# Two track steps behind each P V, paused rows, a gate product of its own and earlier maxima in a two-layer attention kernel

**Trace summary.** The page is one execution under the profiler, slowest core; times in us unless marked ns, Lnnn a source line. Parts: engine busy times, 40 slices in busy tenths (PEclk is TensorE's granted clock), DMA queues, the critical chain, the costliest instruction groups (busy, mean ns, idle before and its releaser), DMA issues. The chain is left out here.

```text
span 2125.7 us, 33711 instructions
## 1 busy us (share of the span) xinstructions
PE 1959.1 (92%) x12890; PEld 766.7 (36%) x12890; DVE 1559.6 (73%) x2908; ACT 1289.4 (61%) x2406; POOL 533.0 (25%) x406
## 2 busy tenths in 40 slices
PE   5799898998989999899997998899999999999996
PEld 3333323332323343443533533223335334334335
DVE  4777798798967749468365476798995996897805
ACT  1156686575745767756765554556874784686760
POOL 1135894651132301022021243212001101102001
PEclk8699999999989999999999999899999999999998
DMA  6833423422153302023024254211020010000000
GB/s 149 166 87 99 132 86 86 103 69 49 30 127 70 79 4 59 16 54 86 3 80 88 54 133 106 67 48 33 7 50 3 14 30 20 14 6 16 4 17 22
DMA packets 96249, 125.61 MB, mean 59 GB/s; under 512 B 25261, under 2 KB 80926, under 8 KB 90958
## 3 DMA queue, kind: packets, MB, share of 16 engines
q1 hardware_dynamic: 93774, 122.84, 24.5%
q10 hardware_dynamic: 2304, 0.53, 0.1%
HBM read 88.90 MB, written 24.74 MB: 53 GB/s over the span
## 5 line engine op out<-in xcount | busy, mean ns | idle before, releaser
L1732 ACT ACTIVATE PT<-ps 128x512 f32<-128x512 f32 (+1 forms) x2112 | 1106.7, 603 | 621.5 <-PE ps L1517 606.7
L1815 DVE TENSOR_REDUCE mx<-ps 128x1 f32<-128x512 f32 x2048 | 1279.2, 680 | 184.0 <-PE ps L1538 180.7
L1517 PE MATMUL ps<-QS,KS 51*128 51x512 bf16 (+3 forms) x4224 | 809.1, 385 | 29.1 <-DMA QS<-mr 11.7
L1538 PE MATMUL ps<-KS,QS 49*128 49x512 bf16 x2048 | 698.1, 391 | 54.9 <-DVE mx L1815 37.3
L1564 PE MATMUL ps<-PT,Vt 128*32 128x512 f32 (+1 forms) x4224 | 576.4, 617 | 0.3 <-ACT Oe L1748 0.3
L1538 PEld LDWEIGHTS ps<-KS,QS 49*128 49x128 bf16 x2048 | 183.7, 95 | 591.4 <-ACT PT L1732 270.7
L1517 PEld LDWEIGHTS ps<-QS,KS 51*128 51x128 bf16 (+3 forms) x4224 | 238.2, 96 | 288.4 <-issue 36.2
L2086 POOL TENSOR_TENSOR OD<-ON,OD 128x1024 f32<-128x1024 f32 x15 | 35.3, 2354 | 507.4 <-DMA OD<-scr_r 507.4
L1564 PEld LDWEIGHTS ps<-PT,Vt 128*32 128x32 f32 (+1 forms) x4224 | 84.0, 109 | 148.3 <-issue 138.4
L1671 PE MATMUL ps<-big 128*128 128x256 f32 x512 | 121.4, 398 | 9.9 <-ACT PT L1732 7.1
L1659 PE MATMUL ps<-XT,big 128*128 128x256 f32 x512 | 123.0, 391 | 1.8 <-DVE XT L1866 1.8
(11 more groups left out here) (110 smaller groups left out, 1082.2 us busy)
## 6 DMA issues: line engine op xcount, KB each, us to landing
scr<-S SPq DMA_DIRECT2D x27, 768.0 KB, 3.7
big<-in_mask_1x1xSxS_ik SPq DMA_DIRECT2D x16, 1024.0 KB, 5.5
QS<-scr SPq DMA_DIRECT2D x32, 384.0 KB, 9.4
KS<-scr SPq DMA_DIRECT2D x24, 384.0 KB, 8.6
QS<-scr SPq DMA_DIRECT2D x32, 256.0 KB, 6.7
ON<-Oe SPq DMA_DIRECT2D x256, 32.0 KB, 2.0
OD<-scr_r SPq DMA_DIRECT2D x32, 256.0 KB
KS<-scr SPq DMA_DIRECT2D x24, 256.0 KB, 4.9
```

The costliest lines, as they stand in the source:

```text
L1517: z = eng.matmul(ps[0:w, it.bank[1 - j], :], KS[lo:hi, part, pr, col:col + w], QS[lo:hi, part, u.qs, pr, :], start=part == 0, stop=part == ...
L1538: return eng.matmul(mbank(it)[:, 0:w], QS[lo:lo + MR, 0, u.qs, pr, 128 * it.tq:128 * it.tq + 128], KS[lo:lo + MR, 0, pr, it.lo:it.hi], sta ...
L1732: eng.activation(PT[0:w, it.pt * 4 + 2 * it.pp + 1 - k, :], ps[0:w, it.bank[k], :], ACT.Exp, scale=0.25).then_inc(S["exp_done"], 1)
L1815: eng.tensor_reduce(out=mx[:, u.b, c, it.i:it.i + 1], in_=mbank(it)[:, 0:it.hi - it.lo], axis=AX.X, op=ALU.max).then_inc(S["max_done"], 1)
```

**Timings so far.**

| what | before |
|---|---|
| median of 3 runs | 2138.08 us (2132.88 to 2138.11) |
| profiled execution: its own time, its span | 2127.64 us, 2125.7 us |
| TensorE busy (matmul) | 1959.1 us, 92% |
| VectorE busy | 1559.6 us, 73% |
| ScalarE busy | 1289.4 us, 61% |
| GpSimd busy | 533.0 us, 25% |
| mean granted TensorE clock | 0.957 |

**Reference program.**

```
x0 = x0 + g * mha(mod(ln(x0)))          # L0, and the same for x1
x  = x  + g * cross(x0 <-> x1)          # each half's queries on the other's keys
x  = x  + g * mlp(mod(ln(x)))
a  = softmax(where(mask == 0, -1e9, q @ k.T / sqrt(16))) @ v    # L1
x  = ln(x + a @ ow + ob)
x  = ln(x + softmax(q @ kc.T / sqrt(16)) @ vc @ ow + ob)        # 1601 context rows
x  = ln(x + relu(x @ w1 + b1) @ w2 + b2)
```

**Change tried.** Five edits of the planner. `bg_step` is called twice behind a step that has a P V, and not behind the others. `work` isn't stepped while moves are pending in `later` and the denominators of a chunk are on their way (`norms` holds 3 of 4 entries). The product of bias and gate becomes an item of its own on GpSimd, listed 12 steps after the load of the bias. The maxima of units ahead of a unit over twice as long open 3, 2 and 1 steps earlier. Held query rows are moved 2 steps after a unit of four key tiles, where it was 9.

```diff
--- before.py
+++ after.py
@@ -29,6 +29,8 @@
 QK = [f"L1_xattn_{p}_{k}" for p in ("sa", "ca") for k in ("qw", "kw", "qb", "kb")]
 
 LEAD = 9
+EARLY = 3
+MSA = 2
 FIN = 1
 MOVE = 9
 SPLIT = (2, 3, 3)
@@ -643,11 +645,16 @@
 
         def gate_bias(g, b):
             it = item("gate_bias")
-            it.g, it.gbi, it.src, it.free, it.mod = g, g % 2, b, mark.get(("gb_free", g % 2)), n["mod_done"]
+            it.g, it.gbi, it.src, it.free = g, g % 2, b, mark.get(("gb_free", g % 2))
             dma(it, f"gb_in{g % 2}", 2)
-            it.done = up(f"gb_done{g % 2}")
-            for r in range(2):
-                mark["gb", (g % 2, r)] = (f"gb_done{g % 2}", it.done)
+
+            def mul(of=it):
+                it = item("gate_mul")
+                it.g, it.gbi, it.landed, it.mod = g, g % 2, of.landed, n["mod_done"]
+                it.done = up(f"gb_done{g % 2}")
+                for r in range(2):
+                    mark["gb", (g % 2, r)] = (f"gb_done{g % 2}", it.done)
+            slow.append([12, mul])
 
         def plain_bias(gbi, b):
             it = item("plain_bias")
@@ -780,7 +787,8 @@
                     norms.pop(0)[1]()
                     nsince[0] = 0
             ends_track.step()
-            work.step()
+            if not (later and norms and len(norms) % 4 == 3):
+                work.step()
 
         def bg_until(k):
 
@@ -820,6 +828,10 @@
             size = [2 * len(ph.kts(c)) for ph, c, _, _ in every]
             begin = [sum(size[:i]) for i in range(total)]
             opens = [0] + [max(begin[k - 1] + 1, begin[k - 1] + size[k - 1] - LEAD) for k in range(1, total)]
+            for k in range(4, total):
+                if size[k] > 2 * size[k - 1]:
+                    for b in range(1, 4):
+                        opens[k - b] -= EARLY * (4 - b) // 3
             k, left, m, step, lo = (1, list(begun), len(begun), 0, 0) if begun else (0, [], 0, 0, 0)
             span = opens[1]
             for i, (ph, c, qs, hg) in enumerate(seq):
@@ -861,7 +873,9 @@
                     fin_step(False, after is not None)
                     if side and step % 3 == 2:
                         side.pop(0)()
-                    bg_step()
+                    if after is not None:
+                        bg_step()
+                        bg_step()
                 if k == i + 1:
                     while left:
                         for g in left.pop(0):
@@ -875,7 +889,7 @@
                     if hg == 3:
                         taken[qs] = False
                         if qs in held_rows:
-                            slow.append([MOVE, held_rows.pop(qs)])
+                            slow.append([MOVE if len(ph.kts(c)) > 4 else MSA, held_rows.pop(qs)])
                         ph.post(c, qs)
             unit0[0] += len(seq)
             if beyond:
@@ -2110,7 +2124,7 @@
                         q.wait_ge(S["aff_mul"], it.mul)
                         eng.tensor_tensor(xs, xs, G[:, it.gl, 1:2, :].to_broadcast([P, 4, D]), ALU.add).then_inc(
                             S[f"x_done{it.c}"], 1)
-                elif it.kind == "gate_bias":
+                elif it.kind == "gate_mul":
                     q.wait_ge(S[f"gb_in{it.gbi}"], it.landed)
                     q.wait_ge(S["mod_done"], it.mod)
                     eng.tensor_tensor(GBt[:, it.gbi], GBt[:, it.gbi], G[:, it.g, :, :], ALU.mult).then_inc(
```

**Outcome.** Change in run time: -0.81%.

| what | before | after |
|---|---|---|
| median (runs) | 2137.56 us (4) | 2116.68 us (4; 2109.75 to 2118.79) |
| ratio, 95% interval | | 0.9919 (0.9893 to 0.9945) |
| profiled execution: its own time, its span | 2127.64 us, 2125.7 us | 2109.75 us, 2107.9 us |
| TensorE busy, idle in the span | 1959.1 us, 166.6 us | 1949.4 us, 158.5 us |
| mean granted TensorE clock | 0.957 | 0.967 |

The kernel became faster by 0.8%. Run again beside the kernel before on one chip, the same changed kernel took 2116.01 us, ratio 0.9916 (0.9893 to 0.9939).

A forecast was written before the change was run, and what follows sets the result against it. TensorE was taken as the bound, busy 1959.1 of 2125.7 us. Gains of 9, 10 and 2 us (21 us) less a 9 us cost gave net 12 us: from 2138 to 2126 us, range 2103 to 2149 us.

The forecast's parts named there:

- Two steps at once as a cost of 9 us: Second track step reads a bank just filled; TensorE waits for ScalarE, 1.2 us at a quarter of about 30 chunks: 9 us lost.
- A quarter of the wait for row maxima, 9 us: TensorE's 37.3 us wait until VectorE's maxima free a bank: earlier maxima and closer score steps take a quarter, 9 us.
- Half of the 20 us of waits for outputs and fetched query rows, 10 us: TensorE's waits of 10.3 and 9.7 us: sooner row moves and no projection work while denominators travel save 10 us.
- 2 us for the gate product: On GpSimd, the gate product no longer holds the queue until its bias lands: 2 us gained.

**Why the prediction was right on the direction and short on the size.**

The time fell as forecast, by 0.81%: from 2137.56 to 2116.68 us, 21 us by the medians and 17 us by the ratio of the runs, where 12 us were forecast. The main cause is the two track steps behind each P V. Without them the other four edits gave nothing (0.9998 of the time before, 0.9919 and 0.9916 with them). The traces show two ways in which they work. Two pieces of L0's MLP that apply its activation (GELU) stand side by side between steps of attention, which need the exponential; so ScalarE changes its table less often and loads one 32 times instead of 48, at 1.28 us each; TensorE's wait for such a piece falls from 8.5 to 1.3 us, and the ten units beside that MLP take 349.7 instead of 360.2 us. And an output projection that is ready fills a wait for a DMA in the ninth unit, 25.0 instead of 31.3 us. The two stretches hold 16.8 of the 17.8 us by which the profiled spans differ. That the table loads are what counts in the first stretch is read from the traces; no run kept the pairs and took the shared loads away. But the eight profiles with the pairs have 32 loads and 267.6 to 273.0 us for units 24 to 31, the two without have 48 loads and 276.2 and 277.6 us.

The pairs alone made the kernel faster by 0.26% only, because stops remain or are new. The pause of the projection track and the gate product apart remove some of them: without the pause the full change stands at 0.9965, without the gate product apart at 0.9953. The shares don't add.

**Two steps at once as a cost of 9 us: the step that failed.** The prediction had TensorE wait for ScalarE between transposes and the projection behind them. That cost is real and smaller: the idle time before projections that read the transposed tile rose from 3.7 to 8.0 us. What it left out are the two gains above: the table loads, which it had nowhere, and what a piece behind P V can fill. In the ninth unit the first scores wait for a DMA with the row maxima; with the output projection ahead of them the wait of 4.80 us became 0.26 us. With the pairs moved to the steps without a P V the whole gain was gone (0.9994). In that kernel the table loads were shared as well, and the ninth unit lost most of its gain (29.8 us); the larger loss came elsewhere, in two waits of about 10 us for VectorE in L1, where it had a layer norm step at the head of its queue that waited 10.91 and 11.44 us for GpSimd.

**A quarter of the wait for row maxima, 9 us: wrong.** That wait grew from 37.3 to 48.2 us, and without the early maxima the kernel was as fast (0.9904, interval 0.9865 to 0.9944). Two of the five edits, early maxima and sooner row moves, did nothing that could be measured; with or without the second the order of work was the same.

**Half of the 20 us of waits for outputs and fetched query rows, 10 us: the size came out, not for the reason given.** Without the pause the kernel lost 0.5%, some 10 us. Of the 9.7 us for query rows, 9.5 us are one wait at 37 us in the head of the kernel, which the prediction itself had set aside; it is still there after the change. The wait for normalised outputs (9.3 us in one piece before, 11.1 us without the pause) fell to 1.9 and 2.6 us in the two profiles of the changed kernel, because the load of the denominators was queued ahead of three moves of key rows instead of behind them. But a wait for query rows took its place (3.9 and 6.2 us), and the total for such rows rose from 9.7 to 13.4 us. The traces show about 2 us of the 10 at this place and 5 us at another, where the denominators' load was queued behind a reload of x; the second loss was absent in another kernel with the same order. The rest isn't accounted for.

**2 us for the gate product: too small, and the wrong place.** Putting it back cost 0.35%, some 7 us. In the kernel before GpSimd stood only 0.88 us for the bias of the MLP, with the layer norm's factor already made, and TensorE had no wait there. With the pairs GpSimd stood for 7.99 us: the layer norm's factor waited behind it, VectorE waited for that with the row maxima behind, and TensorE lost 3.04 us where it otherwise lost 1.34. That stop and the half clock behind it made one unit 38.0 us long instead of 34.4; it is a cost of the pairs that the prediction left out, and this edit takes it back. With the unit behind it that is 5.1 us (83.2 against 78.1); the rest of the 7 us isn't accounted for.

**The clock was no term of the sum.** TensorE's idle time fell by 8.1 us only, but its time at the half clock fell by 41 us (181.5 to 140.4 us). Matmuls of the output projection follow each other after 0.427 us at the half clock and 0.216 us at the full one, so by that factor it is worth up to 21 us (an estimate). In 26 executions of the kernel before, time and mean granted clock went together with a correlation of -0.90, 1.87 us for each 0.001. By the places where it came about it is no second gain but the form that most of the gain took. Some of it is chance: the two profiled executions of the same changed kernel had 140.4 and 159.6 us at the half clock in all; in units 2 to 12 both had 14.1 us idle, but 3.4 and 10.2 us at the half clock, and took 295.3 and 298.0 us. Other executions bear the gain out: the granted clock averages 0.965 over the four later executions of the changed kernel and 0.956 over the six of the kernel before beside them. The Trainium skill ("TensorE: Matmul & The Clock Gate", Part 1) says that the array is held at half rate unless its activity releases it. The trace agrees, with 16 output projection matmuls at 4.77 us behind the wait of 4.80 us and at 3.72 us without it.

**What to carry to other kernels.**

Where TensorE is busy for 92%, look for its few long stops and ask which work in the queue just behind could stand ahead of each; moving 3.7 us of ready matmuls in front of a DMA wait of 4.8 us left 0.26 us of it. Where ScalarE alternates between two functions, look in its timeline for table loads (1.28 us each here) and put pieces with the same function side by side; here such a pair of waits of TensorE, 1.69 and 1.30 us, went with 6.8 us at the half clock. A wait on a load in an in-order engine delays all that stands behind it: keep it apart from the use, also on an engine that is busy for only 25%. Edits of an order of work are to be tried one by one and out of the whole: two of five did nothing here, two others brought nothing without the first, and one of those removed a stop that the first had made.

**What the runs showed of the hardware that was not expected.**

The mean granted clock and the time of one kernel vary together from execution to execution: 26 executions of the kernel before, on one chip, ran from 2125.92 us at 0.960 to 2145.26 us at 0.950. So a profile of one execution can differ from the median by more than an edit is worth: the two profiled executions of the changed kernel had spans of 2107.9 and 2114.6 us, the latter nearly that of the kernel with pairs and pause alone (2117.9 us), while the medians stand 0.26% apart.
